# Two chained attentions on eight cores: maxima turned by one matmul, another order at the start and at the turn between the layers

## The chip, the cores and the metric

One Trainium2 chip, all 8 cores, one image of the batch on each. The cores don't talk to each other. The metric is the device time of the slowest core, in microseconds (us).

## The reference, cut to what matters

For each of 8 images `x` of 128 channels by 1024 pixels:

```python
phi, theta, g = w_phi x + b_phi, w_theta x + b_theta, w_g x + b_g      # 64 rows each
attn = softmax(theta^T phi)                  # 1024 x 1024
x1 = w_mask (g attn^T) + b_mask + x          # layer 0
q = w1b relu(w1a x1 + b1a) + b1b             # 16 rows
k = w2b relu(w2a x1 + b2a) + b2b
out = x1 + x1 softmax(q^T k)^T               # layer 1
```

Everything is float32. Both softmaxes are over 1024 keys and subtract a maximum of each query.

## The kernel before, in words

Each core holds its image on chip. The 1024 queries of a layer are cut into 4 blocks of 256 (block t; 0 to 3 are layer 0, 4 to 7 layer 1), the keys into 4 units of 256 (unit u). For a block and a unit there are these steps:

- `nat`: scores with queries on the partitions, 128x512 at a time, only to take the largest of each query ("max" on VectorE, `maxima`, L637).
- `combine` (L652, or L648 and L650): VectorE makes the negated maxima of 2 chunks of 128 queries, one column each.
- `negmax` (`spread_negmax`, L387): TensorE turns such a column into a row, broadcast over 128 partitions, by one transpose for each chunk; `place_negmax` (L550) copies one row of 256 from PSUM with ScalarE into the operand of the scores (a row of `theta_max` or `q`). The scores then come out with the maximum taken off.
- `st`: scores with keys on the partitions (L411 and L413 in layer 0, L415 in layer 1), 128x512; `exp` on ScalarE (L534) makes `probs` from them.
- `values` (L440): `probs` times values, 8 matmuls of 129 columns, added up in `acc`.

A run is a stretch of units of one block with one maximum: `RUNS` has 12. Blocks 0, 4, 5 and 6 have two runs (`HALVED`), with the first one's sums copied away (`close`, L542) and weighed in later (L669).

At the start theta and phi are projected from the quarters of x as they land (`projection`, L328, three pieces: quarter 0, quarter 1, quarters 2 and 3). Each piece is read out in four ways: `theta_high`, `phi_high`, `phi_with_one` (L501, L612) and the low parts `theta_low` and `phi_low` (L608), which carry what float32 has over the rounded form. The three pieces lie in PSUM banks that `acc[0]`, `st[1]` and `acc[1]` also use, so that `values` of run (0, 1) waits until the last low part of piece 2 is out of `acc[1]`. `fold` (L337, L338) multiplies the mask weights into the value weights, once; `folded` (L521, L522) copies them out. The first maximum is taken over unit 0 alone (`maxima_of_unit`, L627).

At the turn between the layers a block of layer 0 is finished on VectorE (`finish`, L681 and L686, into `v_val`), turned by TensorE (`turn`, L451), copied (`copy_x1`, L561), put through the hidden layer (`conv`, L459; `hidden`, L501 twice; its low part L720) and then through `k` and `q` (L468, L474), each with a high part on ScalarE (`keys` L501, `queries` L576) and a low part on VectorE (L608). The natural scores over the second half of the keys of layer 1 need all four low parts of k.

The order of all this is written out by hand in `STEPS`. Each engine walks the same list and does the steps that it has a part in; `FOLLOWERS` adds to a step what other engines do with its result. Each engine executes in its own order and waits on semaphores. The natural scores share two PSUM banks (`NAT_RING`), the small products two others (`POST_RING`); the turned maxima of runs in `RUNS[2:RUN[6, 0]]` are in the first ring, the others in the second. TensorE may take a bank of a ring only when what was two uses before in that ring has been read.

The loads: SP issues the four quarters of x (L298), waits for all (L300), then issues `xt` and `w_late`; ScalarE issues `w_first` (L581) and behind it `w_value` (L582). GpSimd clears rows, makes the identity (L764, L766) and copies high parts (L771, L775, L784).

Of the kernel before, what the change touches and what calls it, by code (L numbers as in the profile page):

```python
# [48 lines left out]
    ("st", 0, 0), ("g", 0), "nat", "nat", ("g", 1), ("values", 0, 0), ("negmax", 0, 1), "nat", "nat", ("g", 2),  # L49
    ("st", 0, 1),  # L50
    ("st", 0, 2), "nat", ("values", 0, 1), "nat",
    ("st", 0, 3), ("values", 0, 2), ("combine", 1, 0), ("negmax", 1, 0), "nat", ("values", 0, 3),
    ("st", 1, 0), "nat",
    ("st", 1, 1), ("values", 1, 0), "nat",
# [21 lines left out]
    ("st", 6, 3), ("negmax", 7, 0), ("values", 6, 2), ("result", 5),  # L76
# [13 lines left out]
STEPS = [part for step in STEPS for part in [step] + [(name, *step[1:]) for name in FOLLOWERS.get(step[0], [])]]  # L90

# [15 lines left out]
def in_nat(step):  # L107
    return step[0] == "nat" or step[0] == "negmax" and step[1:] in RUNS[2:RUN[6, 0]]
# [7 lines left out]
POST_RING = banks(("negmax", 0, 0), ("fold",), *filter(in_post, STEPS))  # L116
# [17 lines left out]
def attention_program(nc, x, x_turned, first_weights, value_weights, late_weights, out):  # L134
# [3 lines left out]
    with ctx:  # L138
# [37 lines left out]
        negmax = sb("negmax", [P, 2 * QUARTERS, 2, 2], f32r)  # L176
# [39 lines left out]
        part_max_ready = sem("part_max_ready")  # L216
        negmax_ready = sem("negmax_ready")
# [29 lines left out]
        def chunk(c):  # L247
            return slice(c * P, (c + 1) * P)
# [9 lines left out]
        def placed(t, h):  # L258

            return negmax_placed[t, h], 1  # L260
# [53 lines left out]
        def _(pe):  # L314
# [8 lines left out]
            def projection(p):  # L323

                first, last = PIECES[p].start // QUART, PIECES[p].stop // QUART - 1
                for n in range(first, last + 1):
                    pe.wait_ge(x_loaded[n], 16)
                    done = mm(proj(p)[:, (n - first) * QUART:(n - first + 1) * QUART], w_first[:, :W_FIRST], x_sb[:, quart(n)],  # L328
                              start=True, stop=True)
                done.then_inc(made["proj"], 1)  # L330
# [47 lines left out]
            def spread_negmax(t, h):  # L378
# [6 lines left out]
                for i in range(2):  # L385
                    one = (first_max[:, i, 0:1] if (t, h) == (0, 0) else negmax[:, t, h, i:i + 1]).bitcast(f32)
# [472 lines left out]
```

## Time and profile before

| what | us |
|---|---|
| median of 2 runs | 71.61 (71.53 to 71.69) |
| the profiled execution, its own time | 71.42 |
| its span, slowest core | 69.6 |
| spans of the 8 cores | 69.1 to 69.6 |
| TensorE busy, share of the span | 64.4, 93% |
| VectorE busy | 43.2, 62% |
| ScalarE busy | 39.1, 56% |

The span runs from the first to the last instruction of a core; the time has 1.8 us around it. A busy TensorE is not a TensorE at its peak, because its matmuls are pipelined: the distance from one start to the next says what a matmul costs, and the mean length of one is longer than that.

### The profile page before, as it was taken

To read this page: it belongs to the slowest core of one execution; us is meant where nothing else is said; L and a number is where in the kernel's file an instruction comes from. 1 tells how busy PE (TensorE), PEld (TensorE's weight loads), DVE (VectorE), ACT (ScalarE), POOL (GpSimd) and SP (SyncE) were. 2 spreads that over 40 slices of the span, in tenths; PEclk is the share of its full clock that TensorE was granted. 3 is DMA by queue.
4 is the path that set the end of the run, shared out by engine and by line. 5 is a ranking of instruction groups with operands and counts; after the bars stand their busy time and mean duration, and the time that the engine had idled before them with its cause. 6 is when DMAs were issued, how large, how long until landed. Compare 5 with 4: busy or idle time off the path is not lost.

```text
span 69.6 us, 1381 instructions; the slowest of 8 cores (69.1 to 69.6 us)
## 1 busy us (share of the span) xinstructions
PE 64.4 (93%) x476; PEld 59.8 (86%) x476; DVE 43.2 (62%) x103; ACT 39.1 (56%) x85; POOL 8.0 (11%) x18
## 2 busy tenths in 40 slices
PE   3994999989999999999999999999999999999940
PEld 3964798979989999999998997988899999999930
DVE  0008779997977508990299549813966869957050
ACT  0805676591452496646785759399356746646400
POOL 6704430980000000000000000000000000000000
PEclk9999999999999999999999999999999999999999
DMA  0833381000000000000000000000000000022202
GB/s 1 149 119 110 38 322 54 0 0 9 0 0 0 0 0 0 0 0 14 0 5 0 0 0 0 0 9 0 0 0 0 0 0 9 0 75 75 75 0 75
DMA packets 1812, 1.99 MB, mean 29 GB/s; under 512 B 205, under 2 KB 1678, under 8 KB 1806
## 3 DMA queue, kind: packets, MB, share of 16 engines
q1 hardware_dynamic: 1584, 1.77, 8.6%
q10 hardware_dynamic: 222, 0.14, 0.9%
q8 instruction: 4, 0.07, 0.4%
q14 instruction: 2, 0.02, 0.1%
HBM read 1.38 MB, written 0.52 MB: 27 GB/s over the span
## 4 chain that ended last, share of the span: by engine, by line
PE 77%; DVE 8%; DMA 7%; ACT 2%; issue 1%; SPq 1%
PE acc L440 37%; PE nat L376 11%; DMA x_sb<-x_dram 7%; PE st L415 5%; PE st L411 5%; PE st L413 5%; PE post L440 2%; PE post L459 2%; DVE first_max L637 2%; PE post L387 2%; DVE theta L608 2%; PE nat L387 2%; PE post L451 1%; PE acc L328 1%; DVE phi L608 1%; PE post L468 1%
## 5 line engine op out<-in xcount | busy, mean ns | idle before, releaser
L534 ACT ACTIVATE probs<-st 128x512 f32<-128x512 f32 x32 | 19.0, 597 | 13.0 <-PE st L413 7.6
L637 DVE TENSOR_REDUCE part_max<-nat 128x1 f32<-128x512 f32 x28 | 18.6, 688 | 3.2 <-PE nat L376 2.8
L440 PE MATMUL acc<-g_val,probs 128*128 128x129 f32 x128 | 17.0, 275 | 0.1
L440 PEld LDWEIGHTS acc<-g_val,probs 128*128 128x128 f32 x128 | 16.2, 191 | 0.7 <-issue 0.2
L440 PE MATMUL acc<-v_val,probs 128*128 128x129 f32 x112 | 15.2, 275 | 0.0
L440 PEld LDWEIGHTS acc<-v_val,probs 128*128 128x128 f32 x112 | 14.1, 191 | 0.4
L411 PE MATMUL st<-theta,phi 128*128 128x256 f32 x32 | 8.9, 301 | 0.0
L413 PE MATMUL st<-theta_max,phi_one 65*128 65x256 f32 x30 | 7.8, 284 | 0.0
L415 PE MATMUL st<-q,k 128*128 128x256 f32 x32 | 7.4, 312 | 0.0
L376 PE MATMUL nat<-k,q 128*128 128x512 f32 x16 | 6.7, 447 | 0.0
L376 PE MATMUL nat<-phi_one,theta_max 65*128 65x512 f32 x14 | 6.0, 455 | 0.2 <-DVE part_max L637 0.2
L720 DVE TENSOR_TENSOR hid<-hid_f,hid 64x256 fp32r<-64x256 f32 x4 | 1.7, 422 | 7.3 <-ACT hid_f L501 7.3
L411 PEld LDWEIGHTS st<-theta,phi 128*128 128x128 f32 x32 | 6.1, 190 | 0.0
L413 PEld LDWEIGHTS st<-theta_max,phi_one 65*128 65x128 f32 x30 | 5.7, 191 | 0.3
L415 PEld LDWEIGHTS st<-q,k 128*128 128x128 f32 x32 | 5.0, 190 | 0.2
L480 PE MATMUL nat<-warm 128*128 128x128 f32 x14 | 3.4, 433 | 1.1 <-DVE warm L734 1.1
L612 DVE TENSOR_SCALAR phi_one<-acc,w_first 64x256 fp32r<-64x256 f32 (+1 forms) x2 | 1.2, 622 | 4.6 <-PE acc L328 4.6
L480 PEld LDWEIGHTS nat<-warm 128*128 128x128 f32 x14 | 3.1, 330 | 1.1 <-DVE warm L734 1.1
L669 DVE SCALAR_TENSOR_TENSOR both<-first,factor,acc 128x129 f32<-128x129 f32 x8 | 2.4, 347 | 1.6 <-PE acc L440 1.6
L376 PEld LDWEIGHTS nat<-k,q 128*128 128x128 f32 x16 | 2.9, 188 | 0.5 <-issue 0.2
L608 DVE SCALAR_TENSOR_TENSOR k<-post,w_first,k 64x256 fp32r<-64x256 f32 x4 | 2.0, 490 | 1.9 <-ACT k L501 1.9
L376 PEld LDWEIGHTS nat<-phi_one,theta_max 65*128 65x128 f32 x14 | 2.6, 188 | 0.5 <-DVE part_max L637 0.4
(91 smaller groups left out, 83.9 us busy)
## 6 DMA issues: line engine op xcount, KB each, us to landing
x_sb<-x_dram SPq DMA_DIRECT2D x4, 128.0 KB, 4.7
xt<-x_turned_dram SPq DMA_DIRECT2D x1, 512.0 KB, 4.3
out_dram<-res SPq DMA_DIRECT2D x3, 128.0 KB, 1.8
w_late<-late_dram SPq DMA_DIRECT2D x1, 192.0 KB, 4.4
out_dram<-res SPq DMA_DIRECT2D x2, 64.0 KB, 1.7
w_first<-w_dram ACTq DMA_DIRECT2D x1, 68.0 KB, 3.0
w_value<-value_dram ACTq DMA_DIRECT2D x1, 65.0 KB
```

Source lines behind the costliest of these rows:

```text
L376: mm(nat[ring][:, :], queries[:, chunk(c)], keys[:, half(h)], start=True, stop=True).then_inc(nat_ready, 1)
L387: last = transpose(spread_bank(t, h)[:, chunk(i)], one.to_broadcast([P, P]), ident[:, :])
L411: mm(to, phi[:, chunk(m)], theta[:, quart(t)], start=True, stop=False)
L413: last = mm(to, phi_one[:, chunk(m)], queries[:, columns], start=False, stop=True)
L415: last = mm(to, k[:, chunk(m)], q[:, quart(t)], start=True, stop=True)
L440: last = mm(sums_of(n, c), probs[t, u][:, i, chunk(c)], value[:, 2 * u + i, :], start=clears, stop=u == units[-1] and i == 1, skip_group_c ...
L480: mm(nat[0][:, 0:P], warm[:, :], warm[:, :], start=True, stop=True)
L534: run(probs[t, u][:, :, :], st[n % 2][:, :].rearrange("p (m n) -> p m n", m=2), ACT.Exp).then_inc(probs_ready, 1)
L608: return vec.scalar_tensor_tensor(to, bank, bias(column, rows), hi.bitcast(f32), ALU.add, ALU.subtract)
L637: vec.reduce_max(to, nat[NAT_RING["nat", n]][:, :], AX.X, negate=negate).then_inc(part_max_ready, 1)
L669: vec.scalar_tensor_tensor(both[of][:, i, :], first[of][:, i, :], factor[:, of, i:i + 1], acc[n % 2][:, i, :P + 1], ALU.mult, ALU.add).the ...
L720: vec.tensor_tensor(hid[CI:, quart(t)], hid_f[CI:, quart(t)], hid[CI:, quart(t)].bitcast(f32), ALU.subtract).then_inc(hid_lo_ready, 1)
```

## The change

1. Turned maxima. `negmax` has 64 columns for each chunk, of which column 0 is the maximum and the others are zero (a memset on GpSimd, `negmax_zeroed`). One transpose of the 128 columns puts chunk 0's maxima in row 0 and chunk 1's in row 64, for all runs but (0, 0); ScalarE copies them as two rows of 128. (6, 0) goes from the second ring to the first.
2. Start. TensorE: quarter 0, fold, natural scores of unit 0, quarters 1 and 2, turned maxima, quarter 3, natural scores of unit 1. ScalarE does `folded` ahead of what is read from quarter 1. VectorE takes the first maxima ahead of `phi_low(0)`, and does `phi_low(1)` behind `combine_first`. `w_value` is issued by SP behind the first quarter of x.
3. Steps. `values(0, 1)` ahead of the natural scores that stood before it, `nat` ahead of `values(1, 0)`, `g_copied(2)` behind `exp(0, 1)`; at the turn q(2) before k(2), conv(3) before st(5, 0), `negmax(6, 0)` before `values(4, 1)`, `exp(5, 1)` behind `k_hi(3)`; `negmax(7, 0)` before st(6, 3).

```diff
-    ("st", 0, 0), ("g", 0), "nat", "nat", ("g", 1), ("values", 0, 0), ("negmax", 0, 1), "nat", "nat", ("g", 2),
+    ("st", 0, 0), ("g", 0), "nat", ("g", 1), "nat", ("values", 0, 0), ("negmax", 0, 1), "nat", "nat", ("g", 2),
     ("st", 0, 1),
-    ("st", 0, 2), "nat", ("values", 0, 1), "nat",
+    ("st", 0, 2), ("values", 0, 1), "nat", "nat",
...
-    ("st", 1, 1), ("values", 1, 0), "nat",
+    ("st", 1, 1), "nat", ("values", 1, 0),
...
-    ("st", 3, 3), "nat", ("combine", 5, 0), ("values", 3, 2), ("k", 2), ("q", 2),
+    ("st", 3, 3), "nat", ("combine", 5, 0), ("values", 3, 2), ("q", 2), ("k", 2),
...
-    ("st", 5, 0), ("conv", 3), ("values", 4, 1), ("negmax", 6, 0),
+    ("conv", 3), ("st", 5, 0), ("negmax", 6, 0), ("values", 4, 1),
...
-    ("st", 6, 3), ("negmax", 7, 0), ("values", 6, 2), ("result", 5),
+    ("negmax", 7, 0), ("st", 6, 3), ("values", 6, 2), ("result", 5),
...
+STEPS.remove(("exp", 5, 1))
+STEPS.insert(STEPS.index(("k_hi", 3)) + 1, ("exp", 5, 1))
+STEPS.remove(("g_copied", 2))
+STEPS.insert(STEPS.index(("exp", 0, 1)) + 1, ("g_copied", 2))
...
-    return step[0] == "nat" or step[0] == "negmax" and step[1:] in RUNS[2:RUN[6, 0]]
+    return step[0] == "nat" or step[0] == "negmax" and step[1:] in RUNS[2:RUN[6, 0] + 1]
...
-        negmax = sb("negmax", [P, 2 * QUARTERS, 2, 2], f32r)
+        negmax = sb("negmax", [P, 2 * QUARTERS, 2, 2, CI], f32r)
...
             for n in range(QUARTERS):
                 sp.dma_start(x_sb[:, quart(n)], x[:, quart(n)]).then_inc(x_loaded[n], 16)
+                if n == 0:
+                    sp.dma_start(w_value[:, :], value_weights).then_inc(value_loaded, 16)
...
-                for i in range(2):
-                    one = (first_max[:, i, 0:1] if (t, h) == (0, 0) else negmax[:, t, h, i:i + 1]).bitcast(f32)
-                    last = transpose(spread_bank(t, h)[:, chunk(i)], one.to_broadcast([P, P]), ident[:, :])
+                if (t, h) == (0, 0):
+                    for i in range(2):
+                        one = first_max[:, i, 0:1].bitcast(f32)
+                        last = transpose(spread_bank(t, h)[:, chunk(i)], one.to_broadcast([P, P]), ident[:, :])
+                else:
+                    both_chunks = negmax[:, t, h, :, :].bitcast(f32).rearrange("p c o -> p (c o)")
+                    last = transpose(spread_bank(t, h)[:, :P], both_chunks, ident[:, :])
...
             projection(0)
-            projection(1)
+            fold()
             pe.wait_ge(rows_ready, 2)
             nat_of_unit(0)
+            projection(1)
             projection(2)
             pe.wait_ge(ident_ready, 1)
             spread_negmax(0, 0)
+            projection(3)
             nat_of_unit(1)
-            fold()
...
-                copy(operand[r:r + 1, columns], spread_bank(t, h)[r:r + 1, :QUART]).then_inc(negmax_placed[t, h], 1)
+                    for i in range(2):
+                        copy(operand[r:r + 1, chunk(t % QUARTERS * 2 + i)],
+                             spread_bank(t, h)[i * CI:i * CI + 1, :P]).then_inc(negmax_placed[t, h], 1)
...
             theta_high(0)
             phi_high(0)
+            folded()
             phi_with_one(1)
+            place_negmax(0, 0)
             theta_high(1)
-            place_negmax(0, 0)
-            folded()
...
+            maxima_of_unit(0)
             phi_low(0)
-            maxima_of_unit(0)
             phi_with_one(2)
             maxima_of_unit(1)
-            phi_low(1)
...
                     combine_first()
+                    phi_low(1)
                     theta_low(1)
...
+            gp.memset(negmax[:, :, :, :, :].bitcast(f32), 0.0).then_inc(negmax_zeroed, 1)
```

## Rows read from the trace of the kernel before

**Rows 1.** The page: busy time, share of the span and instructions of each engine

```profile
PE 64.4 (93%) x476; PEld 59.8 (86%) x476; DVE 43.2 (62%) x103; ACT 39.1 (56%) x85; POOL 8.0 (11%) x18
```

**Rows 2.** All cores: span and mean granted TensorE clock

```profile
core 4: 69.1 us, clock 1.000
...
core 7: 69.6 us, clock 1.000
```

**Rows 3.** Chain that ended last, opening, core 7: start us, us, what

```profile
10.45 1.30 DVE first_max L637 x2
...
12.67 0.76 DVE phi L608
...
13.46 0.74 DVE theta L608
...
14.98 0.50 PE nat L376
...
18.03 0.22 PE nat L387 x2
```

**Rows 4.** The same chain, the turn and after

```profile
43.00 0.70 PE nat L376 x2
...
45.77 0.36 ACT hid L501
...
46.66 0.43 DVE hid L720
...
48.91 0.77 PE nat L376 x2
```

**Rows 5.** Groups of instructions by line, the turned maxima, a copy and a memset

```profile
L387 PE MATMUL post<-ident,negmax 128*128 128x128 f32 x12 | 2.3, 277 | 0.0
...
L521 ACT COPY w_gm<-post 128x128 f32<-128x128 f32 x1 | 0.3, 265 | 0.3 <-PE post L338 0.3
L764 POOL MEMSET ident<- 128x128 f32 x1 | 0.2, 213 | 0.1
```

**Rows 6.** Timeline of core 4, opening: start us, us, instruction, idle before

```profile
5.65 0.48 PE L356 MATMUL nat<-phi_one,theta_max 65*128 65x256 f32 x2 [0.32 <-DVE phi_one L612]
...
6.05 0.49 DVE L608 SCALAR_TENSOR_TENSOR phi<-acc,w_first,phi 64x256 fp32r<-64x256 f32 x1
...
6.57 0.69 DVE L627 TENSOR_REDUCE first_max<-nat 128x2 fp32r<-128x512 f32 x1
...
8.31 0.36 PE L411 MATMUL st<-theta,phi 128*128 128x256 f32 x1
...
8.82 0.49 DVE L608 SCALAR_TENSOR_TENSOR phi<-st,w_first,phi 64x256 fp32r<-64x256 f32 x1
...
9.84 1.29 DVE L637 TENSOR_REDUCE first_max<-nat 128x1 fp32r<-128x512 f32 x2 [0.53 <-PE nat L376]
...
14.37 0.50 PE L376 MATMUL nat<-phi_one,theta_max 65*128 65x512 f32 x1 [0.23 <-DVE part_max L637]
```

**Rows 7.** Timeline of core 7, loads and GpSimd at the start

```profile
0.74 0.94 POOL L761 MEMSET theta_max<- 1x1024 f32 x1 [0.29 <-POOLq L848]
0.74 1.80 SPq L298 DMA_DIRECT2D x_sb<-x_dram  x4
...
1.17 0.67 ACTq L582 DMA_DIRECT2D w_value<-value_dram  x1
...
6.21 0.70 PE L328 MATMUL st<-x_sb,w_first 128*128 128x256 f32 x2 [0.94 <-DMA x_sb<-x_dram]
```

**Rows 8.** Timeline of core 7, the turn and the end

```profile
46.65 0.37 ACT L542 COPY first<-acc 128x258 f32<-128x258 f32 x1
...
47.79 0.47 ACT L501 ACTIVATE k<-post,w_first 128x256 fp32r<-128x256 f32 x1
...
57.48 2.11 DVE L637 TENSOR_REDUCE part_max<-nat 128x1 f32<-128x512 f32 x3
...
59.74 0.48 PE L415 MATMUL st<-q,k 128*128 128x256 f32 x2
```

More of the change, by code:

```diff
@@ L115 @@
 NAT_RING = banks(*(("nat", n) for n in range(FIRST_UNITS)), *filter(in_nat, STEPS))
-POST_RING = banks(("negmax", 0, 0), ("fold",), *filter(in_post, STEPS))
+POST_RING = banks(("fold",), ("negmax", 0, 0), *filter(in_post, STEPS))
 def run_of(t, u):
@@ L216, in attention_program @@
         part_max_ready = sem("part_max_ready")
+        negmax_zeroed = sem("negmax_zeroed")
         negmax_ready = sem("negmax_ready")
@@ L258, in placed @@
         def placed(t, h):
-            return negmax_placed[t, h], 1
+            return negmax_placed[t, h], 2
         def max_row(t, h):
@@ L321, in take, with projection @@
                 left[:] = given_up
[L323 to L330, printed above, removed]
+            def projection(n):
+                p = piece_of(n)
+                start = n * QUART - PIECES[p].start
+                pe.wait_ge(x_loaded[n], 16)
+                done = mm(proj(p)[:, start:start + QUART], w_first[:, :W_FIRST], x_sb[:, quart(n)], start=True, stop=True)
+                if (n + 1) * QUART == PIECES[p].stop:
+                    done.then_inc(made["proj"], 1)
             def fold():
@@ L549, in place_negmax @@
                     act.wait_ge(nat_ready, FIRST_UNITS + 2)
-                copy(operand[r:r + 1, columns], spread_bank(t, h)[r:r + 1, :QUART]).then_inc(negmax_placed[t, h], 1)
+                if (t, h) == (0, 0):
+                    copy(operand[r:r + 1, columns], spread_bank(t, h)[r:r + 1, :QUART]).then_inc(negmax_placed[t, h], 2)
+                else:
+                    for i in range(2):
+                        copy(operand[r:r + 1, chunk(t % QUARTERS * 2 + i)],
+                             spread_bank(t, h)[i * CI:i * CI + 1, :P]).then_inc(negmax_placed[t, h], 1)
                 if h == 1:
@@ L555, in place_negmax @@
                         act.wait_ge(own_ready, 1)
-                    less = own[:, of, :] if t == 0 else negmax[:, t, 1, :].bitcast(f32)
+                    less = own[:, of, :] if t == 0 else negmax[:, t, 1, :, 0].bitcast(f32)
                     run(factor[:, of, :], less, ACT.Exp).then_inc(factor_ready, 1)
@@ L581, in _ @@
             act.dma_start(w_first[:, :], first_weights).then_inc(first_loaded, 16)
-            act.dma_start(w_value[:, :], value_weights).then_inc(value_loaded, 16)
             act.wait_ge(warm_ready, 1)
@@ L649, in combine @@
                     dve.wait_ge(own_ready, of + 1)
-                    vec.tensor_scalar(negmax[:, t, h, :], own[:, of, :], 0.0, None, ALU.min).then_inc(negmax_ready, 1)
+                    vec.tensor_scalar(negmax[:, t, h, :, 0], own[:, of, :], 0.0, None, ALU.min).then_inc(negmax_ready, 1)
                 else:
-                    vec.reduce_max(negmax[:, t, h, :], maxima_of, AX.X, negate=True).then_inc(negmax_ready, 1)
+                    vec.reduce_max(negmax[:, t, h, :, 0], maxima_of, AX.X, negate=True).then_inc(negmax_ready, 1)
             def combine_first():
+                dve.wait_ge(negmax_zeroed, 1)
                 dve.wait_ge(part_max_ready, FIRST_UNITS + 2)
-                vec.tensor_reduce(negmax[:, 0, 1, :], first_max[:, :, :].bitcast(f32), AX.X, ALU.min).then_inc(negmax_ready, 1)
+                vec.tensor_reduce(negmax[:, 0, 1, :, 0], first_max[:, :, :].bitcast(f32), AX.X, ALU.min).then_inc(negmax_ready, 1)
                 dve.wait_ge(negmax_ready, 1)
-                vec.tensor_tensor(own[:, 0, :], negmax[:, 0, 1, :].bitcast(f32), first_max[:, :, 0].bitcast(f32),
+                vec.tensor_tensor(own[:, 0, :], negmax[:, 0, 1, :, 0].bitcast(f32), first_max[:, :, 0].bitcast(f32),
                                   ALU.subtract).then_inc(own_ready, 1)
@@ L778, in _ @@
             pool.wait_ge(ident_ready, 1)
+            pool.wait_ge(negmax_zeroed, 1)
             gp.memset(g_val[:, :, P:], 1.0).then_inc(ones_ready, 1)
```

## Prediction, made before the change was run

> **What bounds the kernel now.** I read the page first: TensorE is busy for 64.4 of 69.6 us, VectorE for 43.2, ScalarE for 39.1 [rows 1]. Then the cores: every one has the full granted clock, and their spans lie between 69.1 and 69.6 us [rows 2]. Then the chain that ended last, in order of time, for what the end hangs on at each moment. It has three sorts of stretches.
>
> At the opening the chain runs over VectorE: from 10.45 to 14.93 us it goes through maxima and low parts, and TensorE's next natural scores start at 14.98, when the last of these is done [rows 3]. On core 4 the same matmul starts at 14.37 [rows 6]; 0.61 us between these two cores here is 0.5 at the end [rows 2], so nothing behind it evens the cores out. From some 17 to 43 us and from 49 us on TensorE is back to back, and each instruction there costs the distance to the next: two turned maxima 0.22 us [rows 3], so 0.11 each, although one lasts 0.277 [rows 5]. Between, at the turn of the layers, TensorE stands again: the chain passes ScalarE (45.77) and VectorE (46.66 to 47.09) before the k matmul [rows 4]. What the change takes from TensorE alone therefore counts in the second sort of stretch only; in the others the low parts decide.
>
> **Part 1, the turned maxima.** Eleven runs lose one transpose of two, 11 x 0.11 = 1.2 us of TensorE. ScalarE copies two rows of 128 instead of one of 256. A copy of 128 columns lasts 0.265 us [rows 5] and one of 258 columns 0.37, with the next operation 0.27 behind its start (46.65 to 46.92) [rows 8]; I take 0.17 from one short copy to the next, so the pair ends after 0.44 instead of 0.36. The transposes end 0.11 earlier, so a row is placed no later than before: cost 0, at worst 11 x 0.08 = 0.9 if ScalarE were the bound, and it is idle for 44% of the time.
>
> Where do the eleven count? (0, 1) is inside the opening's VectorE chain: 0. (1, 0), (2, 0), (3, 0), (4, 0) are in back-to-back stretches: 4 x 0.11 = 0.44. (5, 0) and (6, 0) fall into the turn: 0. (4, 1) and (6, 1) count, 0.22. (5, 1) is followed by `values(4, 2)`, which already waits for its exponentials: 0. (7, 0) is treated below.
>
> GpSimd's memset of `negmax` (2048 words a partition) is new. Bounds: 0.94 us for 1024 words of one partition [rows 7] gives 1.9 us, 0.21 for 128 words of 128 partitions [rows 5] gives 3.4. I take 1.9, by the length of the pattern. It starts at 3.4, and GpSimd has nothing to do until theta's first part at 5.6: hidden. At 3.4 us the casts are 1.2 late, and `theta_first` is ready at 7.6 instead of 6.5, just before it is wanted: still nothing.
>
> **Part 2, the opening,** on core 4 [rows 6]. Natural scores of unit 0 start at 5.65 and end at 6.13, but VectorE does `phi_low(0)` from 6.05 and takes the maximum at 6.57. Now the maximum starts when the scores are there, at 6.17, 0.40 earlier, and transpose and copy of its row follow 0.40 earlier too. Fold takes the place of quarter 1 ahead of the natural scores, with as many columns (4 matmuls of 128 for 2 of 256), so nothing moves there. st(0, 0), which had fold ahead of it, starts at 7.9 instead of 8.31. The next natural scores follow 0.4 earlier; VectorE first does `phi_low(0)` (6.9 to 7.4), `phi_with_one(2)` (now behind quarter 3, which stands behind the transpose: 7.8 to 8.55) and the maxima of unit 1 (to 9.3), just in time. So the pair of maxima starts at 9.4 instead of 9.84. But `phi_low(1)`, 0.49 us at 8.82 before, where VectorE then idled for 0.53, now stands behind `combine_first`, where nothing hides it. The last low part is done at 13.7 instead of 13.6.
>
> What follows pays that back. Before, TensorE waited at 14.37 for a bank of natural scores, with `values(0, 1)` behind. That step needs only the last low part, and now stands first: it starts at 13.8 and takes 0.9; the natural scores come at 14.7 and, once the second maximum behind the low parts is taken (13.73 + 2 x 0.67), at 15.1. From there st(0, 3) 0.5 and `values(0, 2)` 0.9 bring TensorE to the transpose of (1, 0) at 16.8. VectorE is there at the same moment: natural scores done at 15.6, the last two maxima from 15.23 to 16.6, the combine 0.16. Before, this transpose was at 18.03 on core 7 [rows 3], as the chain has it, with its load 0.2 earlier, and 0.61 less on core 4: 17.2. Gain 0.4. Bounds: 0 if VectorE's added 0.52 reaches (1, 0) undiminished; 0.6 if TensorE never waits for the second bank. `g_copied(2)`, 0.6 us of ScalarE, is hidden behind the exponentials and needed only at 15.9.
>
> `w_value` goes from ScalarE's queue (issued at 1.17) to SP's, as the second of five, and quarters 1 to 3 are issued some 0.42 us later each (the four take 1.80 [rows 7]). On core 7 quarter 1 landed only at 6.2 and TensorE waited for it [rows 7]. Now quarter 1 is wanted only behind the natural scores at 6.0, and `w_value` at 4.75 to 5.1. Such a core would lose 0 to 0.4 instead of the 0.5 of now. But the slowest core decides, and a late `w_first` makes one just as slow, so I count 0.1 (0 to 0.4).
> Here a rule of the Trainium skill speaks against the move: "DMA: Bandwidth & Descriptors", on issuing engines that are not separate queues, has SP's and ScalarE's transfers interleave on the same 16 DMA engines, so that another issuer saves only issue time. By that rule the 0.1 is 0, since the same bytes are ahead of quarter 1 and it is issued later.
>
> **Part 3, the turn.** q(2) before k(2): q's low part is done 0.45 earlier, which removes TensorE's wait in the natural scores at 43.00 (0.70 for two, where 0.46 is usual [rows 4]); but k's low part is then the last before `finish(3)`, 0.09 later than q's was, and the transposes of `v_val` wait for that. Net 0.1 later. Then conv(3) starts right behind `values(4, 0)`, ahead of st(5, 0), and ScalarE does `hidden` before `exp(5, 0)`: at 45.4 instead of 45.66. The low part of hid is done at 46.8 instead of 47.09, k(3) starts 0.3 earlier. ScalarE's queue to `k_hi(3)` then holds `exp(5, 0)`, two row copies and the copy of `acc`, before it was that copy, one row copy and `exp(5, 1)`: 0.08 more. So `k_hi(3)` starts between 47.4 and 47.65 instead of 47.79 [rows 8] and the natural scores that need its low part at 48.5 to 48.7 instead of 48.91 [rows 4]. Gain 0.3 (0.1 to 0.45).
>
> `negmax(7, 0)` before st(6, 3): VectorE's three maxima end at 57.48 + 2.11 = 59.59, the combine 0.2 later, 59.8 [rows 8]. TensorE reached st(6, 3) at 59.74 and, with (6, 1)'s transpose gone, would be there at 59.63, so it waits 0.2. The row is placed before st(7, 0), which before was 0.06 late. 0.11 + 0.06 - 0.2 = 0.
>
> **Sum,** against the profiled execution (span 69.6, 1.8 around it, its own time 71.42): 0.4 + 0.44 + 0.3 + 0.22 + 0.1 = 1.46, so 69.96. The median of the runs before is 0.19 above that execution, so 70.15 us, 2.04% below 71.61. About 2%, 1.43 us, is what a measurement of this kernel can tell from no change; the forecast lies on that edge.
>
> **Rivals.**
> A. The savings of TensorE are given back at the engines that follow (0.33). VectorE is at its limit in the opening and again at 57.5, ScalarE's order at the turn is longer. For it: three of eleven transposes are already counted as nothing for this reason. Against it: VectorE and ScalarE idle often in 17 to 43 us. Opening 0.1, transposes 0.44, turn 0.1, end 0.1: 0.74 less, 70.87 us.
> B. Everything counts (0.2): opening 0.6, nine transposes 1.0, turn 0.45, a steadier slowest core 0.3: 2.3 less, 69.3 us.
> C. Slower (0.03): the memset of 64 columns a chunk holds GpSimd. Place: ahead of the casts of theta and `theta_first`, for which st(0, 0) waits at 7.9. It decides from 3.7 us on, every further us of it is one of the kernel; above 5.1 us it eats the 1.46, above 6.6 the kernel is over 2% slower. At 6 us of memset: 70.15 + 2.3 = 72.45 us. Against it: 3.4 us is the upper bound above.
> D. The new placing of `w_value` does not do what it should (0.04): it lands as late as quarter 1 did on core 7, 6.2, and fold holds the first natural scores to 6.65 on the slowest core, as late as before (6.55); the whole gain of the opening is gone there: 71.61 - 0.96 = 70.65 us.
>
> **How the numbers follow.** The forecast, 70.15, has 0.40, with 69.7 to 70.5 as its own range; A 0.33, B 0.20, C 0.03, D 0.04. The range 69.4 to 71.0 holds the forecast, D, A and most of B. Over 2% faster means below 70.18: 0.22 of the forecast's 0.40, all of B, some 0.04 of A: 0.48. Within 2%: 0.49. Slower: 0.03, C.
>
> **What would show it.** Right: 11 transposes fewer and half the instructions of the turned maxima at the same 0.27 us each; the chain's opening still on the low parts of VectorE, the wait for a bank at 14.37 gone; `k_hi(3)` earlier relative to `hid`; a wait for the combine before `negmax(7, 0)`. Wrong: st(0, 0) waiting for GpSimd; TensorE waiting for `w_value` at the start; new waits of TensorE for ScalarE between 17 and 43 us; or (0, 1) and (5, 1) gaining too, which leads to B.

## The result, and the profile of the kernel after

The time rose from 71.58 us (median of 10 executions beside it) to 72.93 us (median of 12): ratio 1.0204, 95% interval 1.0183 to 1.0225. The forecast was 70.15 us. The ratio compares executions close to the fastest of each kernel, which for before are those without a core that is late in the way shown below (32 of the 79 beside the experiments have one, and all of after), and the cores of an execution of 77 us or more (six kernels have one each), in which the granted clock of some cores is 0.83 to 0.84, are counted nowhere below.

The page of the kernel after, busy time, share of the span and instructions of each engine; it answers to [rows 1]. The page is that of the slowest core, core 1:

```profile
PE 66.6 (94%) x465; PEld 61.4 (86%) x465; DVE 43.1 (61%) x103; ACT 41.0 (58%) x96; POOL 9.7 (14%) x19
```

TensorE has 11 instructions less and is busy for 2.2 us more, because on this core its matmuls last longer until 10.5 us, as shown next. ScalarE has 11 more and is busy for 1.9 more. The cores, span and mean granted clock; they answer to [rows 2]:

```profile
core 0: 69.5 us, clock 1.000
core 1: 71.1 us, clock 1.000
...
core 3: 68.8 us, clock 1.000
...
```

The five others are at 69.1 to 69.5 us. One core is 1.6 us behind the next, and seven are where they were before. So there are two questions: what holds core 1 back, and why the other seven gained nothing.

**Core 1.** Timeline of TensorE on core 1 of the kernel after, from the first projection on (start us, us, instruction, idle before):

```profile
4.20 1.06 PE L338 MATMUL acc<-x_sb,w_first 128*128 128x256 f32 x2
5.06 0.63 PE L347 MATMUL post<-w_value 65*128 65x128 f32 x2
5.48 0.64 PE L348 MATMUL post<-w_value,w_first 65*128 65x128 f32 x2
6.02 0.77 PE L366 MATMUL nat<-phi_one,theta_max 65*128 65x256 f32 x2
6.58 1.05 PE L338 MATMUL st<-x_sb,w_first 128*128 128x256 f32 x2
...
9.21 0.99 PE L366 MATMUL nat<-phi_one,theta_max 65*128 65x256 f32 x2
...
10.21 0.41 PE L428 MATMUL st<-theta_first,phi_one 65*128 65x256 f32 x1
...
10.60 0.28 PE L428 MATMUL st<-theta_first,phi_one 65*128 65x256 f32 x1
```

The same of core 3, the fastest:

```profile
4.18 0.60 PE L338 MATMUL acc<-x_sb,w_first 128*128 128x256 f32 x2
4.61 0.39 PE L347 MATMUL post<-w_value 65*128 65x128 f32 x2
...
5.53 0.47 PE L366 MATMUL nat<-phi_one,theta_max 65*128 65x256 f32 x2 [0.31 <-DVE phi_one L632]
5.84 0.60 PE L338 MATMUL st<-x_sb,w_first 128*128 128x256 f32 x2
...
7.36 0.59 PE L366 MATMUL nat<-phi_one,theta_max 65*128 65x256 f32 x2
```

A pair of projection matmuls lasts 0.60 us on core 3 and 1.06 on core 1. Core 1 is at the lower of the clock's two levels, 1.2 GHz, until about 10.5 us, where a scores matmul goes from 0.41 to 0.28; core 3 is at 2.4 GHz from its first projection at 4.18. From 5 to 10 us core 1 falls some 2 us behind core 3, without a wait on TensorE, and that stays to the end (71.1 against 68.8). The mean granted clock is given as 1.000 for both, and so is that of every stretch of core 1 before 10.5 us; here the length of one matmul shape tells more than that column. That 1.06 us is the length at 1.2 GHz is shown further down, on a core for which the column does give 0.50. In the kernel before, every core of the profiled execution was at 2.4 GHz by 7 us.

I call a core *late* when its span is 70.7 us or more. In every profiled execution here such a core is one whose matmuls last 1.06 until 9.9 to 11 us, and there is a gap: no core rises between 7.2 and 9.9. After has 21 late cores of 96, in all 12 executions counted (26 of 104 with the one of 77.07 us, as in the expectations below). Before has 46 of 632, in 32 of the 79 executions beside the experiments.

**The other seven.** Mean span of the cores that aren't late: 69.23 us after, 69.35 before. Parts of the forecast are there, and given back. Groups of instructions on core 3 after, which answer to [rows 5]:

```profile
L402 PE MATMUL nat<-ident,negmax 128*128 128x128 f32 x6 | 1.7, 282 | 0.0
...
L402 PE MATMUL post<-ident,negmax 128*128 128x128 f32 x5 | 1.5, 295 | 0.1
```

Eleven transposes instead of 22, as forecast. The opening on core 3 after, in time order; it answers to [rows 3, 6]:

```profile
9.27 1.37 DVE L657 TENSOR_REDUCE first_max<-nat 128x1 fp32r<-128x512 f32 x2
...
10.73 0.61 POOL L794 CAST theta<-theta_max 64x512 fp32r<-64x512 f32 x1 [1.38 <-ACT theta_max L517]
10.76 0.16 DVE L678 TENSOR_REDUCE negmax<-first_max 128x2 fp32r<-128x6 f32 x1
...
10.95 0.40 DVE L680 TENSOR_TENSOR own<-negmax,first_max 128x2 f32<-128x2 f32 x1
...
13.20 0.74 DVE L628 SCALAR_TENSOR_TENSOR theta<-acc,w_first,theta_max 64x512 fp32r<-64x512 f32 x1
...
13.49 0.60 ACT L550 ACTIVATE probs<-st 128x512 f32<-128x512 f32 x1 [1.40 <-PE st L428]
...
14.24 1.13 PE L455 MATMUL acc<-g_val,probs 128*128 128x129 f32 x8
```

The pair of maxima starts at 9.27 (forecast 9.4), but the last low part ends at 13.94 instead of 13.7, mostly because the small subtraction at L680 lasts 0.40 us, where before (L659) it took 0.16. `values(0, 1)` starts at 14.24, forecast 13.8, and what it waited for longest is the exponential of st(0, 1), done at 14.09. Before, it started at 14.70 on core 4; at the next maximum, (1, 0), the lead is gone: the load of its transpose starts at 17.18 against 17.15.

The turn on core 4 before, which at the transpose of (1, 0) was level with core 3 of after:

```profile
46.54 0.38 PE L468 MATMUL post<-hid,w_qk 128*128 128x256 f32 x1 [0.23 <-DVE hid L720]
...
47.02 1.06 PE L440 MATMUL acc<-v_val,probs 128*128 128x129 f32 x8
47.19 0.48 ACT L501 ACTIVATE k<-post,w_first 128x256 fp32r<-128x256 f32 x1
...
48.92 1.05 PE L440 MATMUL acc<-v_val,probs 128*128 128x129 f32 x8
```

The same on core 3 after, which answers to [rows 4, 8]:

```profile
46.15 0.39 PE L483 MATMUL post<-hid,w_qk 128*128 128x256 f32 x1
46.16 0.52 ACT L570 CAST q<-nat 1x128 fp32r<-1x128 f32 x2
...
46.49 1.06 PE L455 MATMUL acc<-v_val,probs 128*128 128x129 f32 x8
...
46.71 0.38 ACT L558 COPY first<-acc 128x258 f32<-128x258 f32 x1
...
47.11 0.47 ACT L517 ACTIVATE k<-post,w_first 128x256 fp32r<-128x256 f32 x1
...
47.62 0.49 DVE L628 SCALAR_TENSOR_TENSOR k<-post,w_first,k 64x256 fp32r<-64x256 f32 x1 [1.52 <-ACT k L517]
...
48.21 0.79 PE L386 MATMUL nat<-k,q 128*128 128x512 f32 x2 [0.42 <-issue]
48.84 0.83 PE L455 MATMUL acc<-v_val,probs 128*128 128x129 f32 x6
```

The k matmul starts 0.39 us earlier than before (46.15 against 46.54) and `values(5, 0)` 0.53, but `k_hi(3)` only 0.08 (47.11 against 47.19; the 47.79 of [rows 8] is the slowest core's). Between them ScalarE is back to back, and two rows of 128 keep it for 0.55 us: they start at 46.16 and the next copy at 46.71. So TensorE stands 0.42 us ahead of the natural scores that want the low part of k, and behind them `values(5, 1)` is at 48.84 against 48.92: 0.5 us of lead become 0.1.

### The profile page after: what moved, and what is told of

Read it like the earlier page. It is cut to its first block, busy times and chain, and to the rows that moved or that the text cites. A ratio compares the mean times of both kernels' runs of the same rounds, so it can differ in the third digit from the quotient of the medians.

```text
span 71.1 us, 1374 instructions; the slowest of 8 cores (68.8 to 71.1 us)
## 1 busy us (share of the span) xinstructions
PE 66.6 (94%) x465; PEld 61.4 (86%) x465; DVE 43.1 (61%) x103; ACT 41.0 (58%) x96; POOL 9.7 (14%) x19
## 4 chain that ended last, share of the span: by engine, by line
PE 88%; DVE 4%; ACT 3%; issue 1%; DVEq 0%
PE acc L455 36%; PE nat L386 11%; PE st L426 6%; PE st L428 6%; PE nat L495 5%; PE st L430 5%; PE acc L338 4%; PE post L474 2%; DVE first_max L657 2%; PE post L455 2%; PE post L357 2%; PE post L466 2%; PE nat L366 2%; PE st L338 1%; PE post L402 1%
## 5 line engine op out<-in xcount | busy, mean ns | idle before, releaser
L338 PE MATMUL acc<-x_sb,w_first 128*128 128x256 f32 x6 | 3.2, 634 | 0.0
L570 ACT CAST q<-post 1x128 fp32r<-1x128 f32 x8 | 2.1, 257 | 1.8 <-PE post L402 1.7
```

Source lines behind the costliest of these rows:

```text
L338: done = mm(proj(p)[:, start:start + QUART], w_first[:, :W_FIRST], x_sb[:, quart(n)], start=True, stop=True)
L570: copy(operand[r:r + 1, chunk(t % QUARTERS * 2 + i)], spread_bank(t, h)[i * CI:i * CI + 1, :P]).then_inc(negmax_placed[t, h], 1)
```

## The experiments

### Which part brings the late cores

Four kernels take one part of the change each. They ran on one chip, where before had 71.76 us (median of 7) and 7 late cores of 56.

**The change with the old opening:**

```diff
             projection(0)
-            fold()
+            projection(1)
             pe.wait_ge(rows_ready, 2)
             nat_of_unit(0)
-            projection(1)
             projection(2)
-            pe.wait_ge(ident_ready, 1)
+            projection(3)
...
+            act.dma_start(w_value[:, :], value_weights).then_inc(value_loaded, 16)
...
-            maxima_of_unit(0)
             phi_low(0)
+            maxima_of_unit(0)
```

> The changed kernel with the opening of before (TensorE's, ScalarE's and VectorE's order ahead of STEPS, phi_low(1) ahead of the maxima, w_value on ScalarE's queue); the turned maxima by one matmul and the new STEPS stay. Theory (the opening's order keeps TensorE of some cores at half clock to 10 us): no core at 71 us more often than in the kernel before, slowest core 69.0 to 69.4 us, time 71.0 to 71.5. Rival (the memset, the rings or the single transpose make the cores of 71 us): they stay, one or more of 8 in nearly every run, time 72.9.

Measured: 73.1 us (71.38 to 73.26, 4 executions), 5 late cores of 32, the others 69.5 (median). The time missed the expectation; the count, 5 of 32, can't be told from before's 7 of 56. The trace tells what the late cores have in common. TensorE on core 3, a late one:

```profile
6.21 1.22 PE L336 MATMUL st<-x_sb,w_first 128*128 128x256 f32 x2 [0.95 <-DMA x_sb<-x_dram]
6.87 0.99 PE L364 MATMUL nat<-phi_one,theta_max 65*128 65x256 f32 x2
```

In the old order a late core is one whose quarter 1 of x came late (0.78 to 0.95 us of waiting on each of the three late cores in profiled executions of this opening), and the clock rose at 10.1 to 10.3. The wait alone isn't enough: core 7 of the kernel before waited 0.94 us and was at 2.4 GHz behind it [rows 7]. In the new order nothing waits, and the cores are late all the same. So both openings have late cores, for different reasons, and how many must be counted over many executions.

**The new opening alone** (before, with the queue of each engine up to `STEPS`, the load of `w_value` and `phi_low(1)` as after):

```diff
             projection(0)
-            projection(1)
+            fold()
             pe.wait_ge(rows_ready, 2)
             nat_of_unit(0)
+            projection(1)
...
-            fold()
```

> The kernel before with the opening of the change alone; two transposes, no memset, old STEPS. Theory: cores 1.8 us above the others in nearly every run, time 73.0 to 73.4. Rival: none, time 71.2 to 71.6.

Measured: 73.03 us (72.95 to 73.11), ratio 1.020 (1.0155 to 1.0244), 6 late cores of 32 and at least one in each of the four executions; the others 69.4. The opening alone gives the whole loss and no gain. By the forecast it had none to give by itself: the last low part came 0.1 later, and `values(0, 1)` ahead, which was to pay that back, is a part of the new `STEPS`.

**One transpose, two copies and the memset alone** (before, with these edits):

```diff
-                for i in range(2):
-                    one = (...)
-                    last = transpose(spread_bank(t, h)[:, chunk(i)], one.to_broadcast([P, P]), ident[:, :])
+                    both_chunks = negmax[:, t, h, :, :].bitcast(f32).rearrange("p c o -> p (c o)")
+                    last = transpose(spread_bank(t, h)[:, :P], both_chunks, ident[:, :])
...
-                copy(operand[r:r + 1, columns], spread_bank(t, h)[r:r + 1, :QUART]).then_inc(negmax_placed[t, h], 1)
+                    for i in range(2):
+                        copy(operand[r:r + 1, chunk(t % QUARTERS * 2 + i)],
+                             spread_bank(t, h)[i * CI:i * CI + 1, :P]).then_inc(negmax_placed[t, h], 1)
```

> The kernel before with the turned maxima by one matmul alone. My forecast counted 6 transposes, 0.66 us: time 70.9. Rival A of the prediction (given back at the engines that follow, above all since the row now takes two copies of ScalarE): 0 to 0.3 us, time 71.3 to 71.6.

Measured: 73.18 us (71.95 to 73.64), 7 late cores of 32, the others 69.6, which is 0.2 more than before. Late cores spoil the time; the others say that this edit, by itself, doesn't pay.

**The new `STEPS` alone** (before, with the order of `STEPS` and the two moved followers of after):

```diff
+STEPS.remove(("exp", 5, 1))
+STEPS.insert(STEPS.index(("k_hi", 3)) + 1, ("exp", 5, 1))
```

> The kernel before with the new STEPS alone (with g_copied(2) and exp(5, 1) moved). My forecast for the turn of the layers and values(0, 1): 0.3 to 0.6 us gained, time 71.0 to 71.3. Rival: the waits come back one step later, within 0.2 us of 71.6.

Measured: 72.91 us (72.63 to 73.16), 4 late cores of 32, the others 69.25. A miss as a time, for a reason that the edit can't touch, since nothing before 8 us differs from before. Four executions were too few: of before's own, two in five have a late core. From here on I judge by counts over more executions, and by the spans of the cores that aren't late.

### What stands in the place decides

The place behind projection 0 is where core 1 above had `fold` with 65 rows, where the old order has a projection with 128. Three kernels move `fold` and its copy to the end of the opening and fill the place with nothing, with two matmuls of 65 rows or with two of 128; the filler's result isn't read. A fourth puts the 128-row filler into the kernel before, whose quarter 1 is then projected behind the first natural scores.

```diff
             projection(0)
-            fold()
+            for _ in range(2):
+                mm(post[POST_RING["fold",]][:, :P], w_first[:CI + 1, :W_FIRST], x_sb[:CI + 1, :P], start=True, stop=True)
             pe.wait_ge(rows_ready, 2)
...
             nat_of_unit(1)
+            fold()
```

(That is the one of 65 rows; the one of 128 has all of `w_first` and `x_sb`, the empty one no loop.)

> The changed kernel with fold moved back behind the natural scores of unit 1 (and its copies behind theta_high(1)), so that nothing stands between the projection of quarter 0 and the natural scores of unit 0. Theory (what TensorE does between 4.9 and 6.6 us decides whether a core still at half clock rises at 6.5 to 7.1 us or only after 10 us): some 0.9 us without a matmul, so at least as many cores near 71 us as in the changed kernel (26 of 104), rather 15 to 20 of 48. Rival (the place of fold is without effect, cores at 71 us come with late loads alone): 12% of cores, as in the kernel before (7 of 56).

> As s1, with two matmuls of 65 rows and 128 columns in the empty place, whose result nobody reads: the same shape as fold. Theory: as the changed kernel, 25% of cores near 71 us (12 of 48). Rival (what counts is that TensorE has anything to do): 0 to 2 of 48.

> As s2, but with all 128 rows, as the projection of quarter 1 has them. If the rows count beside the time: 0 to 2 of 48 cores near 71 us, and the time without them 71.2 to 71.4. If only the load of w_value and x made them: as s1.

> The kernel before with two matmuls of 128 rows (result unread) behind the projection of quarter 0, and quarter 1 projected behind the natural scores of unit 0, so that a late quarter 1 leaves TensorE no gap. Theory: the cores near 71 us that the kernel before has (7 of 56) go to 0 to 2 of 48, time 71.4 or below in every run. Rival: no change, 12%.

| in the place | us, median | ratio | late cores | the others |
|---|---|---|---|---|
| nothing | 73.54 (73.26 to 75.11) | 1.0269 (1.0216 to 1.0322) | 18 of 48 | 69.6 |
| 65 rows | 73.53 (71.70 to 74.91) | none given | 10 of 48 | 69.7 |
| 128 rows | 71.97 (71.86 to 73.84) | 1.0057 (1.0029 to 1.0086) | 3 of 96 | 69.8 |
| before, 128 rows added | 71.56 (71.31 to 79.36) | 1.0016 (0.9987 to 1.0045) | 0 of 88 | 69.4 |

The order of the rows is the one that the theory gave; 18 and 10 of 48 are hardly apart, 3 of 96 is clear of both. With 128 rows in the place the counts are as expected, and the times above the 71.4 expected. The one late core of 128 rows in a profiled execution is one whose first weights came late: its projection 0 starts at 5.24 instead of 4.20. With nothing in the place a core could even lose the clock that it had. Windows of core 3 of that kernel (busy us of each engine, then the granted clock, the share of DMA and GB/s):

```profile
core 3: us, PE busy (x) PEld busy (x) DVE busy (x) ACT busy (x) POOL busy (x), PEclk, DMA share, GB/s
4.00:7.50 3.50, 1.93 (x9) 1.27 (x9) 1.33 (x3) 0.94 (x2) 2.06 (x5) 1.00 0.29 76
7.60:10.90 3.30, 3.30 (x14) 2.77 (x13) 2.04 (x4) 1.35 (x4) 1.33 (x3) 0.50 0.57 202
```

TensorE was busy for 1.93 of 3.50 us, then had half the clock for 3.3 us while it was busy throughout. The same pair of projection matmuls on that core, once in the first stretch and once in the second, at a granted clock of 1.00 and of 0.50:

```profile
6.93 0.59 PE L338 MATMUL st<-x_sb,w_first 128*128 128x256 f32 x2
...
8.44 1.06 PE L338 MATMUL acc<-x_sb,w_first 128*128 128x256 f32 x2
```

And with 128 rows in the place a core that starts at 1.2 GHz rises in time. TensorE on core 1 of that kernel:

```profile
5.05 1.06 PE L499 MATMUL post<-x_sb,w_first 128*128 128x128 f32 x4
...
6.58 0.89 PE L338 MATMUL st<-x_sb,w_first 128*128 128x256 f32 x2
7.30 0.60 PE L338 MATMUL acc<-x_sb,w_first 128*128 128x256 f32 x2
```

Up to 6.58 these are the start times of core 1 of the kernel after; there the projections go on at 1.06, here they go to 0.60. The Trainium skill, "TensorE: Matmul & The Clock Gate", Part 1 (The HAM clock gate), has the array begin at half rate and go to full rate with its activity, and says that how many matmuls run cold differs between executions of one kernel. By that rule late cores can come and go with what is issued in the opening; the traces agree (rises at about 4 to 7.2 us, or not before 9.9). The table of the same page's section "Why this matters for your kernels" takes a matmul of few rows to last as long as one of 128; the traces agree here too (0.28 at 65 and at 128 rows), and the counts show that alike in length isn't alike in effect on the clock.

### The fold with 128 rows

If the 65 rows are the cause, the change should be cured by zero rows alone. `w_value` is padded from 65 rows to 128; order and number of instructions stay as after.

```diff
-VALUE_ROWS, VALUE_COLS = CI + 1, 2 * P
+VALUE_ROWS, VALUE_COLS = P, 2 * P
```

> The changed kernel, whole, with w_value padded with zero rows to 128 rows, so that fold stands where the change has it but with all 128 rows. Theory (rows count): the cores near 71 us go from 25% to at most 3%, the others stay at a median of 69.3, time 71.2 to 71.5. Rival (it was the place of fold, or its data): 20% or more near 71 us, time 73.

Measured: 71.43 us (71.29 to 71.82, 12 executions), ratio 1.0012 (0.9988 to 1.0037), 0 late cores of 96. From 72.93 to 71.43 us by zeros. TensorE on core 3, which starts at 1.2 GHz:

```profile
4.20 1.06 PE L338 MATMUL acc<-x_sb,w_first 128*128 128x256 f32 x2
5.05 0.63 PE L347 MATMUL post<-w_value 128*128 128x128 f32 x2
5.48 0.63 PE L348 MATMUL post<-w_value,w_first 128*128 128x128 f32 x2
```

The starts and lengths are those of core 1 above (5.06 and 5.48, 0.63 and 0.64), so neither the larger load of `w_value` nor longer matmuls explain the difference. This core ended at 69.4 us. Together with the fillers, whose rows change without `w_value`, this settles that the 65 rows in that place made the time slower; how rows act on the clock, it doesn't show.

**The same with two transposes and one copy again, no memset** (undoes the third experiment's edits, the ring of (6, 0) among them):

> v1 without the turned maxima by one matmul: two transposes and one copy, as before. If the single transpose with its two copies gives back more than it saves: the undisturbed cores at 69.1 to 69.2, time 71.1 to 71.2. If it saves what it should: 69.6 or more, time 71.6.

Measured: 71.17 us (median of 12; all but one of 78.96 between 71.07 and 71.49), ratio 0.9966 (0.9941 to 0.9991), 0 late cores of 88, mean span 69.04. That is ahead of both kernels, and 0.34 us a core ahead of the version with the single transpose: the edit that was to bring most of the gain loses. The next part asks why.

**Before, filled, with the new `STEPS`** (two transposes):

> s4 (opening of before with 128 rows of filler) with the new STEPS, two transposes: undisturbed cores 69.2 (as e4, 69.25 median), hardly any near 71 us, time 71.2 to 71.4, below s4 by 0.2.

Measured: 71.48 us (71.17 to 71.76), ratio 1.0011 (0.9984 to 1.0037), 0 late cores of 96, mean span 69.26, where before had 69.35 on the same chip. So of the 0.31 us that the version above gains per core, the new `STEPS` have about 0.1 by themselves; the rest comes with the new opening and `STEPS` together, as the opening alone gave none.

### Why the single transpose loses

Before, with each row copied as two of 128 and nothing else:

```diff
-                copy(operand[r:r + 1, columns], spread_bank(t, h)[r:r + 1, :QUART]).then_inc(negmax_placed[t, h], 1)
+                    for i in range(2):
+                        copy(operand[r:r + 1, chunk(t % QUARTERS * 2 + i)],
+                             spread_bank(t, h)[r:r + 1, chunk(i)]).then_inc(negmax_placed[t, h], 1)
```

> The kernel before with both transposes, but the row copied in two halves of 128 (the result is the same). If the second copy of ScalarE is what gives the transposes' gain back: undisturbed cores 0.3 to 0.9 us above before's 69.4. If it is hidden, as I predicted: 69.4.

Measured: 72.8 us (71.72 to 78.83, 4 executions), 2 late cores of 24; the others' mean is 69.51, 0.15 above before. That is less than the 0.34 lost, and below the 0.3 expected if this were the cause. But its trace held the clue: a pair of copies lasts 0.39 to 0.42 us in it at every run, and 0.52 to 0.54 in the kernel after. There the first copy reads row 0 of the bank and the second row 64; here both read the row of the destination. So four kernels with the padded fold cross the two: two transposes or one, and which rows the copies read.

```diff
 two transposes:
+                        copy(operand[r:r + 1, chunk(t % QUARTERS * 2 + i)],
+                             spread_bank(t, h)[i * CI:i * CI + 1, chunk(i)]).then_inc(negmax_placed[t, h], 1)
 or                          spread_bank(t, h)[r:r + 1, chunk(i)]
 one transpose:
-                             spread_bank(t, h)[i * CI:i * CI + 1, :P]
+                             spread_bank(t, h)[0:1, :P]
```

> The padded fold with two transposes (69.04 us mean span of the cores with a full clock), its row now copied as two of 128, the first from row 0 and the second from row 64 of the bank, where all rows are alike. In the kernel after such a pair lasts 0.52 to 0.54 us, in the one with two copies from the same row 0.40 to 0.42. Theory (the change of row between the copies makes the second wait for the first): the pair lasts 0.52 to 0.54, mean span 69.35 to 69.5. Rival (the pair of the change is long because of the single transpose or its bank): the pair lasts 0.42, mean span 69.2.

> The same with both copies from the row of the destination. Both theories: the pair lasts 0.40 to 0.42 us, mean span 69.15 to 69.2, 0.15 above the version with one copy, as in the kernel before.

> The padded fold with the single transpose (69.38), its rows read by one copy that takes row 0 twice; this leaves out the maxima of every second chunk, which get those of the first. Theory (the copies carry the whole loss of the single transpose): one copy of 0.36 us, mean span 68.7 to 69.0, below the 69.04 of two transposes, since 11 of them are gone. Rival (the single transpose, its ring or its memset costs in itself): 69.2 to 69.4.

> The same single transpose with two copies, both from row 0; it leaves out the same maxima. Theory (change of row between the copies): the pair lasts 0.42 us, mean span 69.0 to 69.15. Rival (the single transpose or its bank makes the pair long): the pair lasts 0.52 to 0.54, mean span 69.38 as with the rows 0 and 64.

The six kernels side by side; no core was late in any of them. The first and the last ran on one chip, the four between on another, where before's mean spans were 69.35 and 69.32. With the single transpose go its memset and the ring of (6, 0); the fourth and fifth leave out the maxima of every second chunk.

| transposes | copies | a row or pair lasts | us, median | mean span |
|---|---|---|---|---|
| two | one of 256 | 0.36 | 71.17 | 69.04 |
| two | two, one row | 0.42 | 71.34 (71.07 to 71.56) | 69.05 |
| two | two, rows 0 and 64 | 0.53 | 71.79 (71.56 to 71.85) | 69.71 |
| one | one of 256 | 0.36 | 70.63 (70.57 to 70.73) | 68.52 |
| one | two, one row | 0.41 | 70.67 (70.61 to 70.85) | 68.59 |
| one | two, rows 0 and 64 | 0.54 | 71.43 (71.29 to 71.82) | 69.38 |

ScalarE in the kernel with two transposes and rows 0 and 64, core 3:

```profile
18.48 0.53 ACT L564 CAST theta_max<-nat 1x128 fp32r<-1x128 f32 x2 [0.69 <-PE nat L396]
```

and in the one whose copies read one row:

```profile
18.11 0.42 ACT L564 CAST theta_max<-nat 1x128 fp32r<-1x128 f32 x2 [0.69 <-PE nat L396]
```

All four pairs have the length that the theory gave, and all four mean spans lie outside its ranges: its prices were wrong. The second copy by itself costs next to nothing here (0.01 and 0.07; 0.15 in the kernel before). Reading another row than the copy before costs 0.66 with two transposes and 0.79 with one, for 11 pairs that are 0.12 us longer. And the single transpose gives 0.33 to 0.52 where the copies are alike, half to four fifths of the forecast's 0.66.

The 0.12 isn't all that ScalarE loses, as its next operation is late too. At the turn, where a copy of `acc` follows, it starts 0.25 to 0.26 us behind the start of one copy of 256, 0.30 to 0.31 behind that of two from one row, and 0.54 to 0.55 with rows 0 and 64, on all eight cores of each kernel. The first of these on core 3 of the kernel with two transposes and one copy; 46.16 and 46.71 in the kernel after, shown above, are the last:

```profile
46.45 0.34 ACT L560 CAST q<-post 1x256 fp32r<-1x256 f32 x1
46.70 0.36 ACT L552 COPY first<-acc 128x258 f32<-128x258 f32 x1
```

There ScalarE is back to back from `hidden` to `k_hi(3)`, and from the end of the one to the start of the other it takes 1.46 to 1.47 us with rows 0 and 64, 1.20 to 1.21 with two copies from one row: 0.26 of the 0.66 to 0.79 us are lost at this one place.

**The second row by VectorE.** A kernel that computes everything has to read both rows, but not with one engine. VectorE waits for the transpose and copies row 64, ScalarE row 0; padded fold, single transpose:

```diff
-                    for i in range(2):
+                    for i in range(1 if second_on_dve(t, h) else 2):
...
+            def place_second(t, h):
+                if second_on_dve(t, h):
+                    dve.wait_ge(negmax_spread, SPREAD.index((t, h)) + 1)
+                    operand, _, r = max_row(t, h)
+                    vec.tensor_copy(operand[r:r + 1, chunk(t % QUARTERS * 2 + 1)],
+                                    spread_bank(t, h)[CI:CI + 1, :P]).then_inc(negmax_placed[t, h], 1)
```

> The padded fold with the single transpose; row 64 (the second chunk's maxima) is copied by VectorE, for all runs but (0, 0) and (0, 1), and ScalarE copies row 0 only. It computes the whole reference. If the loss of the single transpose is in ScalarE's change of row (69.38 us with it, 68.59 without it), the mean span of the cores comes to 68.5 to 68.9 and the time to 70.6 to 71.0 us. Rival: VectorE, which now waits 0.35 us for each transpose and copies for 0.2, is late with the next maxima: 69.2 to 69.8, 71.3 us or more.

> The same for five runs only, those behind which VectorE idles or has nothing urgent: (1, 0), (2, 0), (3, 0), (6, 0) and (7, 0). Five of ten changes of row are gone: mean span 68.9 to 69.1, 71.0 us. If VectorE's waiting costs in the other five, this one is ahead of the version with all.

In ten runs: 71.94 us (71.80 to 77.92, 6 executions), ratio 1.0088 (1.0068 to 1.0108), mean span 69.78. The rival was right there: VectorE is late. ScalarE and VectorE at run (6, 1), core 3:

```profile
56.98 0.25 ACT L573 CAST q<-post 1x128 fp32r<-1x128 f32 x1 [0.64 <-PE post L405]
...
57.97 0.29 DVE L761 CAST q<-post 1x128 fp32r<-1x128 f32 x1
```

VectorE copied 1 us behind ScalarE, for it had other work. In five runs, those behind which it idles: **70.81 us** (70.72 to 77.34, 6 executions), ratio 0.9931 (0.9917 to 0.9945), mean span 68.70, below the 68.9 to 69.1 expected, no late core of 40. In run (2, 0) VectorE idled and copied even before ScalarE came to it:

```profile
23.79 0.29 DVE L761 CAST theta_max<-nat 1x128 fp32r<-1x128 f32 x1 [0.60 <-PE nat L405]
...
24.30 0.25 ACT L573 CAST theta_max<-nat 1x128 fp32r<-1x128 f32 x1
```

This is the best version that computes the whole reference: 0.7% faster than before's executions without a late core, and 2.1 us faster than the kernel after.

## Why the prediction was wrong

**The step that failed** for the time: the opening was costed as if TensorE had its full clock. The forecast put `fold` in the place of quarter 1 "with as many columns, so nothing moves there". Columns and lengths are right; but `fold` has 65 rows, and with it about a fifth of the cores (21 of 96) stay at 1.2 GHz until 10 us. That costs a late core 1.8 us, and the slowest of eight is the metric. No rival had it. The trace of before gave a reason to ask: on its eight cores the first pair of projections lasts from 0.70 to 1.06 us and the second from 0.59 to 1.06, so the clock rises in the middle of the opening, at another moment on each core. Cores that aren't late end at 69.3 us; with 1.8 for the late one and 1.8 around the span this is 72.9, the time measured.

**The sum of 1.46 us** on the cores that aren't late, where 0.1 was left of it:

- Transposes, 0.44 in layer 0 and 0.22 from then on: 0.46 to 0.52 measured, by the versions with copies from one row, so the size was somewhat too large. What failed is the copies' "cost 0". I took 0.44 us for the pair, from one length for all copies of 128; two from one row take 0.42, two from rows 0 and 64 take 0.54 and hold the next operation as well, which costs 0.79 in all. Its own worst bound, 0.9, was for ScalarE as the bound, "and it is idle for 44% of the time": not at the turn, where it is back to back and the copies of (6, 0) lose 0.26 us.
- Opening, 0.4: missed. The forecast took it at the transpose of (1, 0), and there no lead is left (17.18 against 17.15 for its load; the transpose itself at 17.59 against 17.57 as means over the cores that aren't late). The first maxima came as forecast, but L680 took 0.24 more, and `values(0, 1)` hung on the exponential of st(0, 1), which the forecast had left out.
- Turn, 0.3: made and lost, 0.5 us of lead at `values(5, 0)` and 0.1 at `values(5, 1)`. The forecast had ScalarE's queue to `k_hi(3)` 0.08 longer; from the end of `hidden` to `k_hi(3)` it took 1.46 to 1.47 us on every core where before it took 1.16 to 1.17, 0.3 longer, so `k_hi(3)` came only 0.08 us earlier and the natural scores waited 0.42. Opening and turn together give 0.31 us, in the version with two transposes, less than half of the 0.7 forecast.
- End, 0: the three maxima took 2.00 us instead of 2.11, and the transpose of (7, 0) started at 58.97, right behind the combine; no run has this edit by itself.
- Slowest core, 0.1: the opposite came.
- The memset: forecast 1.9 us and hidden, measured 1.81 from 3.31 on. Rival C is out.
- The load of `w_value`: `fold` began right behind the projection on all eight cores, at 4.61 to 5.13. Rival D is out.

In a row, each step being the difference of two kernels: 69.35 us before, 0.31 less by opening and turn, 0.45 less by the single transpose with copies from one row, 0.79 more by the change of row, 69.38 with the padded fold. Rival A (savings given back, 70.87 us) named the outcome on these cores, at ScalarE and VectorE, and was still too small.

**What stays open.** How the rows of a matmul act on the clock, and how many rows between 65 and 128 are enough: not tried. Why the change of row makes a pair longer and holds what follows, and whether other rows than 0 and 64 do: not tried. Why L680 takes longer: on the three cores read of every kernel with the new `STEPS`, GpSimd's cast of theta starts ahead of it and it takes 0.39 to 0.48 us; in every kernel with the old ones, the new opening alone among them, the cast starts behind it and it takes 0.16. That names the cast as the cause as far as seen; no kernel moves the cast alone. And whether the late cores of the turned maxima alone, the new `STEPS` alone and the two copies alone, 13 of 88, are more than the 46 of 632 of before, which nothing in their edits explains; four executions each don't tell.

## What to carry to other kernels

When matmuls change places in the first microseconds, compare the length of one matmul shape on every core and count cores over ten or more executions: one late core of eight sets the time. Zero rows up to 128 in `fold` cost nothing here and were worth 1.5 us; two matmuls of 128 rows in the early gap of the kernel before took its late cores from 46 of 632 to 0 of 88, for less than 0.1 us on the others. And take the length of a small operation from one with the same rows and the same neighbour, above all where another engine waits for each.

## What was not expected of the hardware

- The clock depended on the rows of the matmuls in one place of the opening: 18 of 48 late cores with nothing there, 10 of 48 with 65 rows, 3 of 96 with 128, and with the fold itself 21 of 96 at 65 rows and 0 of 96 at 128.
- A core can be at 2.4 GHz at 6.93 us (a pair of 0.59) and at 1.2 GHz from 7.6 to 10.9 (a granted clock of 0.50, the same pair 1.06).
- Two ScalarE copies of 128 elements of one row, out of PSUM, take 0.42 us together if they read the same row, and 0.54 if they read rows 0 and 64. One of 256 takes 0.36. ScalarE's next operation starts 0.30, 0.55 and 0.25 us behind their start.
- A subtraction of 128x2 on VectorE took 0.39 to 0.48 us where GpSimd had begun a cast before it, 0.16 where the cast came behind, in all 20 kernels.
